# A graph layer's edge loop: one gather for each tile of edges into a ring of 56 places, raw scores at steps 4 to 7

**Trace summary.** One profiled execution on the slowest core, in us unless ns is written; L12 is line 12 of the kernel. 1 busy time (PEld: TensorE's weight loads), 2 busy tenths in 40 slices (PEclk: granted clock), 3 DMA queues, 4 the chain that ended last, 5 costly groups with the idle time before them and its releaser, 6 DMA issues. The chain is left out here.

```text
span 3237.4 us, 56761 instructions
## 1 busy us (share of the span) xinstructions
PE 2529.6 (78%) x9025; PEld 1725.8 (53%) x9025; DVE 2112.1 (65%) x9709; ACT 1912.2 (59%) x4950; POOL 1912.8 (59%) x1951
## 2 busy tenths in 40 slices
PE   6937777777777777777777677775895999999997
PEld 5724444434344434434444343442684888888886
DVE  6766666666666666666666666674794666666665
ACT  3646566566666566566566566675883555555554
POOL 4077777777777777777777777777272222222222
PEclk8967666677766677677666767777656999999999
DMA  6666666566666666666555555544484212222210
GB/s 196 198 191 172 171 171 171 162 181 171 171 168 171 168 171 171 172 171 175 150 158 158 157 158 159 159 123 119 144 270 115 61 49 52 71 59 69 73 32 15
DMA packets 439742, 459.05 MB, mean 142 GB/s; under 512 B 88524, under 2 KB 370179, under 8 KB 439487
## 3 DMA queue, kind: packets, MB, share of 16 engines
q0 software_dynamic: 109776, 244.14, 27.8%
q1 hardware_dynamic: 302731, 186.22, 20.2%
q10 hardware_dynamic: 26980, 26.23, 2.6%
HBM read 388.31 MB, written 76.38 MB: 144 GB/s over the span
## 5 line engine op out<-in xcount | busy, mean ns | idle before, releaser
L619 POOL DMA_INDIRECT gathered<-node_rows,chunk_src x1616 | 1546.7, 957 | 492.3 <-issue 440.8
L1019 PE MATMUL sums<-gathered,onehot 128*128 128x257 f32 x3328 | 1439.0, 563 | 455.7 <-DVE node_sums L870 205.3
L1019 PEld LDWEIGHTS sums<-gathered,onehot 128*128 128x128 f32 x3328 | 779.4, 268 | 930.4 <-issue 397.1
L949 ACT ACTIVATE onehot<-dist,prob,neg_prob 128x128 f32<-128x128 f32 x1664 | 805.8, 484 | 508.2 <-PE sums L1019 501.6
L870 DVE TENSOR_TENSOR node_sums<-sums,node_sums 128x257 f32 x1560 | 648.7, 416 | 71.1 <-DVE node_sums L870 33.9
L938 ACT ACTIVATE dist<-iota,neg_pos 128x128 f32<-128x128 f32 x1664 | 643.8, 387 | 8.2 <-issue 8.1
L1753 POOL DMA_INDIRECT out<-slot_out,slot_rows x128 | 182.7, 1428 | 595.8 <-DVE slot_out L1683 363.9
L718 DVE CUSTOM_DVE_ANT_0 edge_rows<-edge_rows,we_attn 128x128 f32<-128x128 f32 x1568 | 433.2, 281 | 6.6 <-DMA edge_rows<-in_edge_attr 6.6
L1630 DVE TENSOR_TENSOR h_low<-h_raw,h_high 128x492 fp32r<-128x492 f32 x256 | 169.9, 669 | 262.6 <-ACT h_high L1592 262.4
L867 DVE SCALAR_TENSOR_TENSOR node_sums<-node_sums,factor,sums 128x257 f32 x104 | 50.2, 483 | 414.4 <-PE sums L1019 231.0
L1589 ACT ACTIVATE h_raw<-exp_psH,b1s 128x492 f32<-128x492 f32 x256 | 174.0, 680 | 102.5 <-PE exp_psH L1524 92.7
(11 more groups left out here) (230 smaller groups left out, 3132.3 us busy)
## 6 DMA issues: line engine op xcount, KB each, us to landing
edge_rows<-in_edge_attr SPq DMA_DIRECT2D x195, 512.0 KB
gathered<-node_rows,chunk_src POOLq DMA_INDIRECT x1616
w_raw<-in_L_ffn_w SPq DMA_DIRECT2D x16, 1024.0 KB, 9.4
expert_rows<-zeros SPq DMA_DIRECT2D x64, 249.8 KB
slot_rows<-expert_rows SPq DMA_DIRECT2D x31, 499.7 KB
node_rows<-node_row ACTq DMA_DIRECT2D x13, 903.0 KB, 7.9
node_x<-in_x ACTq DMA_DIRECT2D x13, 896.0 KB, 7.0
out<-slot_row SPq DMA_DIRECT2D x13, 896.0 KB, 5.2
```

The lines of the kernel that those rows point to most:

```text
L619: pool.indirect_dma_start(rows[i][:, g, 0:W], None, D["table"][:, :], bass.IndirectOffsetOnAxis(of(g), 0)).then_inc(gathered[i], 16)
L949: nc.scalar.activation(onehot[:, g % RING, :], dist[:, g % RING, :], ACT.Relu, scale=neg_prob[i][:, g:g + 1], bias=prob[i][:, g:g + 1]).th ...
L1019: nc.tensor.matmul(sums[g % RING][:, 0:S], onehot[:, g % RING, :], rows[i][:, g, 0:S], start=True, stop=True).then_inc(step_summed, 1)
```

**Starting point.**

- median of three runs: 3239.5 us (3236.66 to 3246.23)
- profiled execution: 3239.16 us, span 3237.4 us
- granted TensorE clock, mean: 0.769 of full speed
- busy: TensorE matmul / VectorE / ScalarE / GpSimd: 2529.6 / 2112.1 / 1912.2 / 1912.8 us
- gathers into the chunk buffers: 1664, of which 1616 by loaded indices

**Computes.**

```python
h = layernorm(x) @ Wn.T + bn
e = edge_attr @ We.T + be
a = leaky_relu(sum((h[src] + e) * attn, axis=-1))
m = segment_max(a, dst);  a = exp(a - m[dst])
a = a / (segment_sum(a, dst)[dst] + 1e-16)
x = x + relu(segment_sum(h[src] * a[:, None], dst))
x = x + moe(layernorm(x))        # top-1 of 8 experts, capacity 1.25
```

**Patch.** Each tile is gathered once: 1568 gathers in groups of seven, into one ring of eight groups (56 places). A new table holds, for each step, the place of its tile in the ring; TensorE loads 16 of these registers at the start of each chunk and addresses its operand with them. VectorE no longer copies the dot products into an aligned buffer and adds 16 columns at once; it adds one column for each step, with two registers each, four columns at each of steps 4 to 7, and the score steps behind them stand at steps 7 to 15 where they stood at 4 to 12. VectorE loads 16 registers at the chunk's start (32 before), and in the chunk 32 for the columns and two for the counts of gathers to wait for. SyncE frees a group of the ring when the last step that uses it is summed. The loads of masks, bounds, offsets and edge rows move from SyncE's queue to ScalarE's, the edge rows with two half-chunk buffers where there were three.

```diff
-        rows = [sb(f"gathered{i}", [P, G, W]) for i in range(3)]
+        GT, NQ = z.group, z.groups // 2
+        rows = sb("gathered", [P, z.slots_in * W])
+        scores_of = rows[:, W - 1:z.slots_in * W]
-        ea = [sb(f"edge_rows{i}", [P, H, P]) for i in range(3)]
+        ea = [sb(f"edge_rows{i}", [P, H, P]) for i in range(2)]
@@ gpsimd: the gathers
-                        if g % 4 == 0:
-                                pool.wait_ge(step_summed, (c - 3) * G + g + 4)
-                        pool.indirect_dma_start(rows[i][:, g, 0:W], None, D["table"][:, :],
-                                                bass.IndirectOffsetOnAxis(of(g), 0)).then_inc(gathered[i], 16)
+                        if not early(q, 4):
+                            pool.wait_ge(space, 2 * q + h - 7)
+                        if not early(q, 1):
+                            pool.wait_ge(gathered[h], 16 * GT * q)
+                        for u in range(GT):
+                            at = (2 * k + h) * GT + u
+                            pool.indirect_dma_start(rows[:, at * W:(at + 1) * W], None, D["table"][:, :],
+                                                    bass.IndirectOffsetOnAxis(of, 0)).then_inc(gathered[h], 16)
@@ sync: frees a group
+                        sp.wait_ge(step_summed, sp.value_load(turns[0:1, ds(m + 2 * k + h, 1)], min_val=1, max_val=z.table))
+                        sp.sem_inc(space, 1)
@@ vector: the raw scores
-                    for g in range(g0, g1):
-                        if ahead:
-                            edge_dots(*ahead, g, g + 1)
-                        op = nc.vector.tensor_copy(aligned[:, g:g + 1], dots[:, ds(columns[g], 1)])
-                    v.wait_ge(gathered[i], 16 * G * (n + 1))
-                    nc.vector.tensor_tensor(raw[:], rows[i][:, :, W - 1], aligned[:], ALU.add).then_inc(raw_ready, 1)
+                        for h in range(2):
+                            v.wait_ge(gathered[h], v.value_load(table[0:1, 3 * G + h:3 * G + h + 1], min_val=16 * GT,
+                                                                max_val=16 * GT * NQ))
+                    at = 4 * k
+                    v.load(quarter[0:4], table[0:1, G + at:G + at + 4])
+                    v.load(quarter[4:8], table[0:1, 2 * G + at:2 * G + at + 4])
+                    for g in range(4):
+                        column = v.snap(quarter[g], min_val=0, max_val=LEAD + z.table - 1)
+                        slot = v.snap(quarter[4 + g], min_val=0, max_val=(z.slots_in - 1) * W)
+                        op = nc.vector.tensor_tensor(raw[:, at + g:at + g + 1], dots[:, ds(column, 1)],
+                                                     scores_of[:, ds(slot, 1)], ALU.add)
-                return quarters + [
-                    lambda: (raw_scores(), scores()), forward, backward, ends_forward, ends_backward,
-                    lambda: (open_segment(), open_rise()), lambda: (end_columns(), first_segments()), last_segments,
-                    centre, nothing, nothing, nothing]
+                return [
+                    lambda: dot_quarter(0), lambda: dot_quarter(1), lambda: dot_quarter(2), lambda: dot_quarter(3),
+                    lambda: (keep(), raw_scores(0)), lambda: raw_scores(1), lambda: raw_scores(2),
+                    lambda: (raw_scores(3), scores()), forward, backward, ends_forward, ends_backward,
+                    lambda: (open_segment(), open_rise()), lambda: (end_columns(), first_segments()), last_segments, centre]
@@ scalar: the loads
+                        if with_tables and g == 5:
+                            act.wait_ge(step_added, c * G + 1)
+                            load_tables(act, (i + 2) % 3, c + 2)
+                        if with_edges and g in (8, 11):
+                            load_edges(act, c + 3, g // 11)
@@ tensor
-                nc.tensor.matmul(sums[g % RING][:, 0:S], onehot[:, g % RING, :], rows[i][:, g, 0:S],
+                nc.tensor.matmul(sums[g % RING][:, 0:S], onehot[:, g % RING, :], rows[:, ds(slots[g], S)],
                                  start=True, stop=True).then_inc(step_summed, 1)
+                    slots = load_slots(i, None if early(c, 1) else n)
                     for g in range(G):
-                        tile(i, c, g)
-                        if not last and g == 8:
+                        tile(i, c, g, slots)
+                        if not last and g == 11:
                             turn_scores(c + 1)
-                        if not last and g == 9:
+                        if not last and g == 12:
                             turn_ends(c + 1)
-                        if not last and g == 12:
+                        if not last and g == 15:
                             turn_back(c + 1)
```

More of the change, by code:

```diff
@@ L62, in __init__ @@
         self.table = self.step_blocks * P
+        self.group, self.ring = 7, 8
+        self.slots_in = self.group * self.ring
+        self.groups = self.dot_chunks * CHUNK_STEPS // self.group
+        assert self.groups * self.group == self.dot_chunks * CHUNK_STEPS and self.groups % self.ring == 0
+        assert self.chunks * CHUNK_STEPS == self.table
         self.pad_edges = self.table * P
@@ L93, in prepare @@
     pad_node = NT * P - 1
-    assert 0 < K - z.tiles <= P
+    assert 0 < K - z.tiles <= P and TL // P == B - 1
+    assert all(t * 1171 >> 16 == t // z.slots_in and t * 9363 >> 16 == t // z.group for t in range(K))
     with ExitStack() as ctx:
@@ L172, in _ @@
-            sp.dma_start(D["offs"][0:1, 0:CHUNK_STEPS], zero_pads[0:1, 0:CHUNK_STEPS]).then_inc(saved, 16)
-            sp.dma_start(D["offs"][1:2, K:K + CHUNK_STEPS], zero_pads[0:1, 0:CHUNK_STEPS]).then_inc(saved, 16)
-            sp.dma_start(D["bounds"][K:K + 1], T["ones"][0:1, 0:2]).then_inc(saved, 16)
[L175 to L178, removed]
+            dst_rows, C = D["dst_rows"], K // CHUNK_STEPS
@@ new lines, in _ @@
+            sp.wait_ge(offs_ready, 5)
+            for m in range(3):
+                at = 1 if m == 0 else 0
+                sp.dma_start(D["offs"][at:at + C, m, :].rearrange("(b k) g -> b k g", k=GS),
+                             near_t[:, m, :].rearrange("b (k g) -> b k g", k=GS)).then_inc(saved, 16)
+            sp.dma_start(D["offs"][0:C, 3, :].rearrange("(b k) g -> b k g", k=GS), group_t[:]).then_inc(saved, 16)
+            sp.dma_start(D["turns"].rearrange("(b q) -> b q", q=P), turn_t[:]).then_inc(saved, 16)
@@ L200, in _ @@
             for b in range(B):
-                d = rows[:, b, 0, :]
+                d = rows[:, b, :]
                 for m, at, differs in ((1, 0, ALU.is_gt), (2, P - 1, ALU.is_lt)):
@@ L326, in _ @@
             v.wait_ge(near_turned, 1)
-            for m in range(2):
+            for m in range(3):
                 nc.vector.tensor_copy(near_t[:, m, :], psW[0][0:B, m * P:(m + 1) * P]).then_inc(offs_ready, 1)
+            nc.vector.memset(group_t[:], 1)
+            link(nc.vector.tensor_scalar(group_i[:], psW[0][0:B, 3 * P + CHUNK_STEPS - 1:4 * P:CHUNK_STEPS], 9363.0, None,
+                                         ALU.mult))
+            nc.vector.tensor_copy(turn_t[:], psW[1][0:B, 0:P]).then_inc(offs_ready, 1)
+            link(nc.vector.tensor_scalar(group_of[:], group_i[:], 16, None, ALU.arith_shift_right))
+            for h in range(2):
+                link(nc.vector.tensor_scalar(group_n[:], group_of[:], 1.0, float(2 - h), ALU.max, ALU.add))
+                link(nc.vector.tensor_scalar(group_half[:], group_n[:], 1, None, ALU.arith_shift_right))
+                last = nc.vector.tensor_scalar(group_t[:, :, h], group_half[:], float(16 * z.group), None, ALU.mult)
+                if h == 0:
+                    link(last)
+            last.then_inc(offs_ready, 1)
+            v.wait_ge(src_loaded, 48)
+            nc.vector.tensor_copy(src_f[:], src_i[:])
             turn(2)
@@ L332, in _ @@
             link(nc.vector.tensor_copy(rows[:], rows_i[:]))
-            d = rows[:, :, 0, :]
+            d = rows[:]
             nc.vector.tensor_copy(tail[:], d[:, :, P - 1])
@@ L495, in _ @@
             pe.wait_ge(near_ready, 1)
-            for m, one in enumerate((near_row, column)):
-                last = nc.tensor.transpose(psW[0][0:B, m * P:(m + 1) * P], one[:], T["ident"][:])
+            for m, one in enumerate((near_row, column, ring_row, tile_f)):
+                nc.tensor.transpose(psW[0][0:B, m * P:(m + 1) * P], one[:], T["ident"][:])
+            last = nc.tensor.transpose(psW[1][0:B, 0:P], turn_f[:], T["ident"][:])
             last.then_inc(near_turned, 1)
@@ L506, in _ @@
             pe.wait_ge(pos_ready, 1)
-            pe.wait_ge(offs_ready, 2)
-            for n, table in enumerate((starts, rows)):
+            for n, table in enumerate((starts, src_f)):
                 for q in range(ceil_div(B, 4)):
@@ L513, in _ @@
                     for b in range(4 * q, min(4 * q + 4, B)):
-                        one = table[:, b, :] if n == 0 else table[:, b, 1, :]
```

(143 more changed lines are left out.)

133 lines of the change are left out of this document (79 added, 54 removed).

**Outcome.** The edit cost 18.8% of the run time.

The kernel after takes 3851.3 us (median of four runs, 3849.26 to 3855.55) against 3240.6 us before (median of four): a ratio of 1.1885, 95% interval [1.1863, 1.1906], 611 us slower. The profiled execution spans 3850.7 us at a mean granted TensorE clock of 0.719 (0.769 before).

The account below looks back on a forecast made before the run. The prediction took the ring of VectorE, ScalarE and TensorE, 20.1 us a chunk, as the edge stage's pace. Adding 1.1 us over 97 chunks, 107 us, less 33 for gathers, gave +74 us: 3312 us, range 3220 to 3400.

Parts of the forecast that it names:

- 1.15 us for a raw-score step, 4.6 us for four: Steps 4 to 7 on VectorE: eight register loads and four additions each should last about 1.15 us, 4.6 us in all.
- the forecast's sum from step 4 to the next chunk: Edge stage, per chunk: 4.6 + 8.0 + 4.4 = 17.0 us, against 14.7 us before the change.
- The price of a load: VectorE's register loads: about 0.1 us a register, from 32 loads filling 3.1 us before the next first step.
- The total: Growth of an edge-stage chunk: +1.5 us less overlap of loads with other work, counted as +1.1 us over 97 chunks, 107 us.
- The 16 aligned copies: VectorE's copies of dot products, 145 ns each and mostly overlapped: leaving them out takes 0.8 us a chunk off.
- The eight steps from score to centring: Score chain in each chunk of the edge stage: its eight steps stay near 8.0 us.
- Gathers were said not to pace the stage: Edge stage: gathers run almost back to back at 1.25 us, yet only 33.3 us of VectorE's waits are put down to them.
- The score chain, three steps later: Chunk's end: centring comes last, so three accumulations of 0.65 us each no longer hide its way through exponential, transpose and one-hot.
- The way from the centred scores to the next first step: Chunk border: about 3.5 us, plus some 0.9 on average for every third chunk's loop turn, 4.4 us in all.
- The gathers that fall away: Edge stage: 96 fewer gathers, 120 us of GpSimd time, return at most 33 us.

**Why the prediction was wrong.**

The forecast was 3312 us, slower, with a range of 3220 to 3400; measured were 3851.3 us. The direction held, and the mechanism that was named for it, eight register loads and four additions in each of four steps, is the main cause. Its size was off by a factor of two, and so the change, 611 us, was eight times the 74 us forecast.

**Main cause.** The raw scores hold up VectorE. From step 4 to step 8 a chunk takes 9.45 us where it took 3.68: 5.77 of the 6.31 us by which a chunk grew (20.36 to 26.67 us, 104 chunks). With the raw scores left out of the kernel after, all else in place, it took 3342.5 us, 509 us less. With them done in fours in the kernel before, with gathers and buffers untouched, that one took 3492.8 us, 255 us more. The trace of the kernel after shows where the time goes: register loads, register operations for addresses and additions stand one behind another in VectorE's queue, and only the 0.43 us accumulation covers a part of them.

**The step that failed: 1.15 us for a raw-score step, 4.6 us for four.** The four steps took 4.03, 1.75, 1.71 and 1.96 us on the average. Of the forecast's sum from step 4 to the next chunk, 17.0 us where 21.8 were measured, this term alone is 4.85 us short.

- The price of a load was about right. Eight registers at 0.1 us, read from the gap at the chunk's start, make 0.8 us of the 1.15. Measured are two loads of four, 0.72 us together. In the kernel before, the load of 32 took 2.11 us, and register operations behind it the rest of that gap.
- Only 0.35 us were left for everything else in such a step. From the end of the loads to the next accumulation 0.92 us pass: 0.17 us from one addition to the next, with the register operation for an address (0.10 us) between them, and 0.23 us from the last addition to the accumulation. A step without counts and stalls lasts 1.67 us, so this is 2.1 us of the 4.85 in four steps.
- The two counts of gathers, loaded one by one at step 4 and each followed by its tests, were not counted at all. They take 1.45 us. Loaded at the chunk's start instead, they made step 4 1.33 us shorter (4.03 to 2.70) and the kernel 121 us faster.
- The remaining 1.3 us are mostly in step 4, which also keeps the dot products and tests two more semaphores; some are stalls (below).
- The total was then cut from 1.5 to 1.1 us a chunk because loads may run beside other work. They do run beside the accumulation, but 0.50 us of idle time is left in each step. With one load of four registers fewer in each step and a fixed second operand, the kernel was 219 us faster.

**What held.** The 16 aligned copies were to give 0.8 us a chunk; steps 0 to 3 became 1.04 us shorter. The eight steps from score to centring were to stay near 8.0 us; they took 7.4 on the average. Gathers were said not to pace the stage: after the change GpSimd waits, and from 200 us on no wait on gathers held VectorE for 0.2 us.

**What was half right.** The score chain, three steps later, was to leave the way from the centred scores to the next chunk's first step uncovered. It does: with that alone in the kernel before, the border (step 15 to the next first step) went from 4.73 to 5.70 us. But the kernel took 3239.9 us with it, ratio 1.0007 [0.9997, 1.0016], because VectorE's wait for the end columns, a few steps earlier, fell from 119.7 to 12.1 us. In the kernel after that wait is 142.3 us and the border is 1.06 us longer than before, so there the late chain may have cost up to that, 110 us in all; this was not separated. The way from the centred scores to the next first step was forecast at 4.4 us and took 5.1.

**What stays unknown.** The gathers that fall away were said to return at most 33 us. With the raw scores left out and the counts loaded early, the kernel with the ring took 3155.8 us, 81 us under the kernel before. But that kernel also lacks the 16 copies, and these alone are worth 108 us (1.04 us a chunk), so it does not show that fewer gathers are worth anything.

**Still open.** Some loads stall: of the 832 loads of four registers in the kernel after, 25 took over 0.6 us where the usual one takes 0.35, the longest 1.54 us, 22 us in all. In the kernel before with the raw scores in fours none of 416 did. Why was not tested. The border of every third chunk, where the loop turns, lasts 7.8 us against 4.7; before the change it was 6.9 against 3.7. VectorE has about 2.9 us between the branch and its next instruction in both kernels. ScalarE has about 3.3 us there, 0.2 before, and what that costs was not tested.

The Trainium skill, "Perfetto Trace Analysis", section "Optimizing Scalar/DVE Operations", gives a data-access overhead of about 60 ns for each VectorE operation on SBUF and says that grouping into larger operations can improve throughput where the engine is saturated. The aligned copies agree with it: without them four dot products and an accumulation take 1.20 us, 1.44 with them, 0.06 us a copy. The single additions take more, 0.17 us each, measured, with a register operation ahead of each.

**What to carry to other kernels.**

An engine that sets the pace pays for small operations with addresses from registers by the register work in its queue, one instruction after another. Price them by the spacing of the same kind of operation back to back, not by one that ran in the shadow of a longer one, and count every load of a register, every operation on one, and every wait that sits between two operations of that engine. Before fewer transfers are bought with more control, ask whether the transfers set the pace. Idle time that stands under the name of a DMA, beside many waits of the same length without a name, may be the loading of the count to wait for: move that load and see whether the wait goes with it. And see in the trace whether an edit is there as it was meant: loads that nothing uses may be gone.

**What the runs showed of the hardware.**

- Register loads on VectorE, medians: 0.31 us for one register, 0.35 for four, 1.10 for 16, and 2.11 for 32 (kernel before). The instructions behind a load start when it has ended.
- A 128x1 addition on VectorE lasts 0.16 us, whether one or both operands have their addresses from registers. The next starts 0.127, 0.170 or 0.189 us later, as the register work between them is 0.06, 0.10 or 0.08 us (the last in two instructions). One 128x16 addition: 0.177 us.
- Two counts loaded singly ahead of two waits took 1.45 us of VectorE's queue, and step 4 was 1.33 us shorter without them; at the chunk's start, while TensorE was not ready, the border grew by 0.11 us.
- Delaying a dependent chain by three of 16 steps doubled ScalarE's wait for it (143.9 to 292.7 us in 1200 us) and cost nothing in the kernel before, 1.0007.
- Where VectorE's loop turns, about 2.9 us pass between the branch and its next instruction, before and after the change.
- The granted TensorE clock between 400 and 1600 us (a mean of its two levels, 1.2 and 2.4 GHz) did not go with the length of the chunk alone: 0.64 of full speed at 26.67 us a chunk and 0.82 at 19.40, but 0.69 at 20.36 (before) and 0.75 at 21.77 (raw scores left out).
